# Layer 0's experts weighted per token after their last product on VectorE, and one of four banks of probabilities masked there by a minimum

## The edit

The weights are no longer turned, spread and multiplied in before the down product. The down product of an expert goes to a ring bank of its own, and VectorE then does, for each of four tiles of 128 tokens, `x = bank * weight + x` with the weight as a scalar for each partition (256 instructions of 128x128 in all). `wb`, `wT`, the turn of the weights, its copy and the steps that split the weights into three parts are gone, and so is the third 128x512 instruction of each expert. `ysum` now holds attention's output products alone; it is added to `x` before the last expert is. Of the four banks of probabilities of a half, GpSimd masks three; VectorE masks the fourth with one minimum against `keep`, which holds zero where masked and the largest float elsewhere. The place of some VectorE steps moves: `glu_fn(6)` ahead of `split_h`, and the sums of an expert follow its down product by some steps.

```diff
...
@@ -133,7 +132,9 @@
     def expert(b, e):
         add(b, ("gate", e), "glu_a", e + 1)
         add(b, ("up", e), "glu_b", e + 1)
-        add(b, ("wb", e), "glu_c", e + 1)
+
+    def down(b, e):
+        add(b, ("down", e), "weighted", NT * (e + 1))
 
     def q_jobs(b, a, heads):
         for h in heads:
@@ -174,12 +175,11 @@
                 add(b, ("scores", a, t), "probs_made", NT * a + t + 1)
             if a and more:
                 add(b + 1, "hT", "hT_copied", 1)
-            if a == 0 and b == 0:
-                add(0, "wT", "wT_copied", 1)
             expert(b, 4 * a)
             expert(b, 4 * a + 1)
             for w in range(2):
                 add(b, ("den", a, w), "rden_made", 2 * a + w + 1)
+            down(b, 4 * a)
             if a == 0:
                 q_jobs(b, 1, range(HH))
                 spread_jobs(b, a)
@@ -188,14 +188,17 @@
             else:
                 expert(b, 6)
                 spread_jobs(b, a)
+            down(b, 4 * a + 1)
             pv_jobs(b, a)
             if a == 0:
                 add(b, ("maxT", 1), "maxT_copied", 2)
             expert(b, 4 * a + 3)
+            down(b, 4 * a + 2)
             if a == 0:
                 v_jobs(b, 1, range(NT))
-        if more:
-            q_jobs(b + 1, 0, range(Q_FIRST))
+            elif more:
+                q_jobs(b + 1, 0, range(Q_FIRST))
+            down(b, 4 * a + 3)
         if more:
             q_jobs(b + 1, 0, range(Q_FIRST, Q_SECOND))
         add(b, "x1T", "x1T_copied", 1)
...
@@ -633,10 +634,6 @@
                     mm = pe.matmul(z[:, NE * t:NE * (t + 1)], xT[:, P * t:P * (t + 1)], wr, start=True, stop=True)
                 mm.then_inc(sem["z_made"], 1)
 
-            def turn_weights(up, claim):
-                turn(claim("wT"), lambda t: wpx[:, 24 * t:24 * t + P], lambda t: pe.wait_ge(sem["route0"], up("route0", PER["route0"])) if t == 0 else None,
-                     BF16).then_inc(sem["wT_made"], 1)
-
             def turn_out1(up, claim):
                 turn(claim("ocT"), lambda t: o1v[:, t, :, :].rearrange("p h d -> p (h d)"),
                      lambda t: pe.wait_ge(sem["o1_ready"], up("o1_ready", NG)) if t == 0 else None).then_inc(sem["ocT_made"], 1)
@@ -700,15 +697,13 @@
                     three(o, [w[:, e, :] for w in wg], [m[:, :] for m in xTs]).then_inc(sem["gate_made"], 1)
                     o = claim(("up", e))
                     three(o, [w[:, e, :] for w in wu], [m[:, :] for m in xTs]).then_inc(sem["up_made"], 1)
-                    o = claim(("wb", e))
-                    pe.wait_ge(sem["wT_copied"], up("wT_copied", 1))
-                    pe.matmul(o, selw[:, e, :], wT[:, :], start=True, stop=True).then_inc(sem["wb_made"], 1)
 
                 def down0(e):
-                    pe.wait_ge(sem["glu_c"], up("glu_c", e + 1))
-                    if e == 0 and b:
-                        pe.wait_ge(sem["out_ready"], up("out_ready", 0))
-                    add_product(glc[:, e % 2, :], wd[:, e, :], e == 0, e == NE - 1).then_inc(sem["down0_added"], 1)
+                    o = claim(("down", e))
+                    pe.wait_ge(sem["glu_b"], up("glu_b", e + 1))
+                    for t in range(NT):
+                        mm = pe.matmul(o[:, P * t:P * (t + 1)], glc[:, e % 2, P * t:P * (t + 1)], wd[:, e, :], start=True, stop=True)
+                    mm.then_inc(sem["down0_made"], 1)
 
                 def down1(e):
                     pe.wait_ge(sem["gelu_made"], up("gelu_made", e + 1))
@@ -716,7 +711,10 @@
 
                 def out0(a, c):
                     pe.wait_ge(sem["oT_made"], up("oT_made", CH * a + c + 1))
-                    add_product(oT[:, c % 2, :], wo0[:, CH * a + c, :], False, False).then_inc(sem["out0_added"], 1)
+                    n = CH * a + c
+                    if n == 0 and b:
+                        pe.wait_ge(sem["out_ready"], up("out_ready", 0))
+                    add_product(oT[:, c % 2, :], wo0[:, n, :], n == 0, n == 2 * CH - 1).then_inc(sem["out0_added"], 1)
 
                 def spreads0(a):
                     pe.wait_ge(sem["rden_made"], up("rden_made", 2 * (a + 1)))
@@ -782,7 +780,6 @@
                     if a == 0 and b:
                         add_out1(up_last)
                     if a == 0 and b == 0:
-                        turn_weights(up, claim)
                         pe.wait_ge(s_const, 5)
                         pe.wait_ge(s_split, 3)
                         pe.wait_ge(loads["layer0"], 16 * 7)
@@ -796,7 +793,8 @@
                             k = P * t + SEG * w
                             pe.matmul(sums[w][32 * t:32 * t + 32, 0:SEG], epm[:, :], ppm[:, k:k + SEG], start=True, stop=False,
                                       skip_group_check=True)
-                    pe.wait_ge(sem["probs_masked"], up("probs_masked", 8 * (a + 1)))
+                    pe.wait_ge(sem["probs_masked"], up("probs_masked", 6 * (a + 1)))
+                    pe.wait_ge(sem["probs_cut"], up("probs_cut", a + 1))
                     for h in range(HH):
                         for t in range(NT):
                             for w in range(2):
...
@@ -1187,9 +1182,9 @@
                 up, up_next, more = upto(b), upto(b + 1), b + 1 < BATCH
 
                 for a in range(2):
-                    for t in range(NT):
+                    for t in range(NT - 1):
                         for w in range(2):
-                            n = 2 * (NT * a + t) + w + 1
+                            n = 2 * ((NT - 1) * a + t) + w + 1
                             pool.wait_ge(sem["probs_made"], up("probs_made", NT * a + t + 1))
                             if n > 1:
 
@@ -1198,9 +1193,9 @@
                             pool.affine_select(out=block_, in_=block_, compare_op=ALU.is_ge, fill=0.0, base=0,
                                                pattern=[[0, HH], [1, SEG]], channel_multiplier=-1).then_inc(sem["probs_masked"], 1)
                     if a == 0 and more:
-                        pool.wait_ge(sem["probs_masked"], up("probs_masked", 8))
+                        pool.wait_ge(sem["probs_masked"], up("probs_masked", 6))
                         scales0(up_next)
-                pool.wait_ge(sem["probs_masked"], up("probs_masked", 16))
+                pool.wait_ge(sem["probs_masked"], up("probs_masked", 12))
 
                 pool.wait_ge(sem["pv_made"], up("pv_made", 2 * CH))
                 pool.memset(v1[:, :, :, :], 0.0).then_inc(sem["v1_filled"], 1)
...
@@ -1363,19 +1359,10 @@
                 step(up, "route0", dve.reciprocal(T[9], T[8]))
                 step(up, "route0", dve.tensor_tensor(R[11], R[10], wide(T[9]), ALU.mult))
 
-            def route_parts(up):
+            def route_scale(up):
 
                 step(up, "route0", dve.tensor_scalar(R[12], R[11], 0.5, None, ALU.mult))
-                step(up, "route0", dve.tensor_copy(wp[:, :, 0:NE], R[12]))
-                step(up, "route0", dve.tensor_tensor(R[13], R[12], wp[:, :, 0:NE], ALU.subtract))
-                step(up, "route0", dve.tensor_copy(wp[:, :, NE:2 * NE], R[13]))
-                step(up, "route0", dve.tensor_tensor(wp[:, :, 2 * NE:3 * NE], R[13], wp[:, :, NE:2 * NE], ALU.subtract))
                 assert count["route0"] == PER["route0"], count
-
-            def copy_weights(b):
-                up = upto(b)
-                dve.wait_ge(sem["wT_made"], up("wT_made", 1))
-                dve.tensor_copy(wT[0:24, :], bank(b, "wT").bitcast(BF16)[0:24, 0:S]).then_inc(sem["wT_copied"], 1)
 
             def add_output(up):
                 dve.wait_ge(sem["out1_added"], up("out1_added", 1))
...
@@ -1449,16 +1436,27 @@
 
                     dve.wait_ge(sem["tanh_made"], up("tanh_made", e + 1))
                     if e:
-                        dve.wait_ge(sem["glu_c"], up("glu_c", e))
+                        dve.wait_ge(sem["glu_b"], up("glu_b", e))
                     dve.scalar_tensor_tensor(glu[:, :], act[:, e % 2, :], 1.0, bank(b, ("gate", e)), ALU.add, ALU.mult).then_inc(sem["glu_a"], 1)
                     dve.wait_ge(sem["up_made"], up("up_made", e + 1))
                     dve.wait_ge(sem["glu_a"], up("glu_a", e + 1))
-                    dve.tensor_tensor(glu[:, :], glu[:, :], bank(b, ("up", e)), ALU.mult).then_inc(sem["glu_b"], 1)
-                    dve.wait_ge(sem["glu_b"], up("glu_b", e + 1))
                     if e >= 2:
-                        dve.wait_ge(sem["down0_added"], up("down0_added", e - 1))
-                    dve.wait_ge(sem["wb_made"], up("wb_made", e + 1))
-                    dve.tensor_tensor(glc[:, e % 2, :], glu[:, :], bank(b, ("wb", e)), ALU.mult).then_inc(sem["glu_c"], 1)
+                        dve.wait_ge(sem["down0_made"], up("down0_made", e - 1))
+                    dve.tensor_tensor(glc[:, e % 2, :], glu[:, :], bank(b, ("up", e)), ALU.mult).then_inc(sem["glu_b"], 1)
+
+                def weighted(e):
+
+                    dve.wait_ge(sem["down0_made"], up("down0_made", e + 1))
```

(75 more changed lines are left out.)

## The computation

```python
xn = _layernorm(x)
x = x + _L0_attn_ref(xn, ...) + _L0_ffn_ref(xn, ...)
xn = _layernorm(x)
x = x + _L1_attn_ref(xn, ...) + _L1_ffn_ref(xn, ...)

def _L0_attn_ref(x, gamma, w_qkv, w_out, pm_k, pm_v):
    ...
    mask = (kj < 0) | (qi >= kj)          # causal inside each segment of 64
    sim = jnp.where(mask, sim, -jnp.inf)
    attn = jax.nn.softmax(sim, axis=-1)
    ...

def _L0_ffn_ref(x, Wg, Wu, Wd, Wr, temperature):
    ...
    weights = _routing_weights(x, Wr, temperature)    # (B, T, 8)
    gate = jnp.einsum('btd,edi->beti', x, Wg)
    up = jnp.einsum('btd,edi->beti', x, Wu)
    h = jax.nn.silu(gate) * up
    e_out = jnp.einsum('beti,eid->betd', h, Wd)
    out = jnp.einsum('bte,betd->btd', weights, e_out)
    return out
```

## Baseline

| | |
|---|---|
| time, median of 3 runs | 1191.04 us |
| time of the profiled execution | 1187.31 us |
| its span in the profile | 1185.2 us |
| PE, matmul | 1093.9 us busy, 92%, 14608 instructions |
| DVE | 770.6 us busy, 65%, 1820 instructions |
| ACT | 562.0 us busy, 47%, 1033 instructions |
| POOL | 255.2 us busy, 22%, 568 instructions |
| chain that ended last | PE 65%, DVE 15%, POOL 6%, DMA 4%, issue 4%, ACT 4% |
| mean granted clock of TensorE | 0.99 |

### Its profile

How to read it: one execution, slowest core, us unless ns; L and a number is a source line. 1 busy time by engine, 2 the same in 40 slices (tenths; PEclk the granted TensorE clock), 3 DMA queues, 4 the chain that set the end, 5 groups by cost and what they waited for, 6 DMA issues and landing times.

```text
span 1185.2 us, 34527 instructions
## 1 busy us (share of the span) xinstructions
PE 1093.9 (92%) x14608; PEld 769.1 (65%) x14608; DVE 770.6 (65%) x1820; ACT 562.0 (47%) x1033; POOL 255.2 (22%) x568
## 2 busy tenths in 40 slices
PE   5799999998999999999999999999999999999887
PEld 4577746776477764777557774677746777477653
DVE  7756776567765676646865578656776567753573
ACT  5434465253643547335563455634465254643235
POOL 1211043110422014220240203411043111412013
PEclk9899999999999999999999999999999999999898
DMA  7000310013000220003010030100310003000120
GB/s 288 21 4 2 95 26 20 4 34 63 25 21 4 71 40 12 21 2 94 17 30 3 2 94 17 30 3 2 95 26 20 4 22 76 16 21 3 62 47 11
DMA packets 34669, 42.96 MB, mean 36 GB/s; under 512 B 3562, under 2 KB 29170, under 8 KB 34482
## 3 DMA queue, kind: packets, MB, share of 16 engines
q1 hardware_dynamic: 34516, 40.76, 12.7%
HBM read 25.54 MB, written 15.20 MB: 34 GB/s over the span
## 4 chain that ended last, share of the span: by engine, by line
PE 65%; DVE 15%; POOL 6%; DMA 4%; issue 4%; ACT 4%; SPq 0%; POOLq 0%; DVEq 0%; ACTq 0%
PE banks L570 12%; DVE mx L1575 7%; PE banks L922 6%; PE banks L554 6%; PE banks L555 5%; PE banks L556 5%; POOL big L1198 5%; PE banks L906 4%; PE banks L894 4%; PE banks L563 3%; PE banks L776 3%; PE banks L748 3%; PE banks L804 2%; DMA KS<-scratch 2%; PE banks L891 2%
## 5 line engine op out<-in xcount | busy, mean ns | idle before, releaser
L1575 DVE TENSOR_REDUCE mx<-banks 128x1 f32<-128x384 f32 (+3 forms) x352 | 204.9, 633 | 80.1 <-PE banks L894 79.1
L1139 ACT ACTIVATE big<-banks 128x512 f32<-128x512 f32 (+1 forms) x352 | 177.3, 559 | 101.6 <-PE banks L906 99.1
L1217 POOL TENSOR_SCALAR_AFFINE_SELECT big<-big 128x128 f32<-128x128 f32 (+2 forms) x352 | 122.5, 348 | 430.4 <-ACT big L1139 420.1
L969 ACT ACTIVATE big<-banks 128x512 f32<-128x512 f32 x192 | 114.5, 598 | 149.1 <-PE banks L556 136.3
L1198 POOL TENSOR_SCALAR_AFFINE_SELECT big<-big 64x512 f32<-64x512 f32 x128 | 83.8, 655 | 326.8 <-ACT big L1056 312.3
L894 PE MATMUL banks<-KS,QS 96*128 96x384 bf16 (+3 forms) x512 | 117.8, 299 | 0.0
L906 PE MATMUL banks<-QS,KS 98*128 98x256 bf16 (+3 forms) x512 | 114.5, 300 | 2.9 <-DMA QS<-mrows 2.4
L1041 ACT ACTIVATE act<-banks 128x512 f32<-128x512 f32 x64 | 38.4, 600 | 141.5 <-PE banks L556 141.5
L922 PE MATMUL banks<-big 128*32 128x512 f32 (+3 forms) x1024 | 95.5, 445 | 7.6 <-POOL big L1217 7.2
L1469 DVE TENSOR_TENSOR oT<-banks,spread 128x512 f32<-128x512 f32 x64 | 42.8, 689 | 76.5 <-PE banks L570 46.5
L1113 ACT ACTIVATE act<-banks,small 128x512 f32<-128x512 f32 x64 | 44.0, 687 | 99.4 <-PE banks L556 99.4
(11 more groups left out here) (236 smaller groups left out, 2165.4 us busy)
## 6 DMA issues: line engine op xcount, KB each, us to landing
scratch<-big SPq DMA_DIRECT2D x16, 384.0 KB, 2.9
QS<-scratch SPq DMA_DIRECT2D x32, 192.0 KB, 4.0
KS<-scratch SPq DMA_DIRECT2D x32, 192.0 KB, 4.6
scratch<-big SPq DMA_DIRECT2D x16, 256.0 KB, 2.5
xin<-in_x SPq DMA_DIRECT2D x8, 256.0 KB, 2.8
x<-in_x SPq DMA_DIRECT2D x8, 256.0 KB, 3.1
scratch<-big SPq DMA_DIRECT2D x16, 128.0 KB, 2.4
out<-hn SPq DMA_DIRECT2D x8, 256.0 KB, 2.4
```

Source lines behind the costliest of these rows:

```text
L969: scalar.activation(dst, src, ACT.Copy).then_inc(sem[done], 1)
L1139: scalar.activation(ring[:, m % RING, 0:w * k], bank(b, ("scores1", m))[:, 0:w * k], ACT.Exp)\
L1217: pool.affine_select(out=block_, in_=block_, compare_op=ALU.is_ge, fill=0.0, base=0, pattern=[[0, k], [1, P]], channel_multiplier=-1).then ...
L1575: dve.reduce_max(mx1[:, 0, t, h0:h0 + k], bank(b, ("rough1", slot))[:, 0:w * k].rearrange("p (h k) -> p h k", h=k), AX)\
```

## Measured

New time over old: 0.985, so faster.

| | before | after |
|---|---|---|
| time, median of 4 runs | 1190.66 us | 1174.15 us (1172.51 to 1177.98) |
| ratio after to before | | 0.985, 95% interval 0.9817 to 0.9883 |
| span of the profiled execution | 1185.2 us | 1170.5 us |
| mean granted clock of TensorE in it | 0.990 | 0.981 |

The account below looks back on a forecast made before the run. The prediction took TensorE to bound layer 0. Savings of 14.7, 2.7 and nearly 12.5 us (together 30) less losses of 4 and 1 us gave 1191 - 30 + 5 = 1166 us, range 1156 to 1179 us.

Parts of the forecast that it names:

- 64 products step in 0.23 us each, 14.7 us.: On TensorE's chain in layer 0: the 64 spreading products removed save 0.23 us each, not 390 ns, 14.7 us in all.
- Nearly all 12.5 us of waiting for GpSimd go.: At the denominators: with two masks fewer GpSimd should be ready before TensorE, so nearly all 12.5 us of waiting go.
- The turn of the weights, half of eight transposes that take 0.68 us, is 0.34 us a batch, 2.7 us.: On TensorE: removing four of eight transposes that take 0.68 us saves 0.34 us in each of 8 batches, 2.7 us.
- The end of layer 0 gives 4 us back.: At the end of layer 0: VectorE's sums and addition stand in sequence, moments about 0.5 us later per batch, 4 us lost.
- The minimum fitted into idle time of VectorE: On VectorE: the minimum was claimed to fit where VectorE idles before the first gate; 16 minimums of 0.69 us, 11 us.
- 73 forecast: On VectorE: 256 instructions of 128x128 that read a bank, at 286 ns each, were claimed to take about 73 us.
- the way to the other side: Before the attention outputs: sums well over 0.4 us or queued put VectorE 1 to 2 us behind per half; about 1195 us.
- The forecast's own terms for VectorE: VectorE's work: about 73 us of sums and 11 us of minimums added, 44 us of multiplications gone, a rise of some 35 us.
- 1 us for small waits: Allowance of 1 us lost to small waits on banks and on VectorE before the attention outputs.

## Looking back

### Why the prediction was right, and its gain too large

The main cause of the outcome is the stretch between the first scores and the denominators of each half, where GpSimd's masks and TensorE's own products ran side by side. The masks ended last there, 0.54 us behind TensorE in half 1 and 1.05 us in half 2. In the two profiles these stretches shrink by 8.4 and 10.1 us over the kernel, 18.5 us, which is more than the whole difference of the spans (14.7 us). Four kernels tell the parts of the change from each other; the stretches are medians of batches 2 to 8, and the first three times were taken side by side:

| | half 1 | half 2 | time |
|---|---|---|---|
| neither part | 8.61 us | 8.61 us | 1192.7 us |
| only the experts' part (spreading products and third multiplication gone), all masks on GpSimd | 8.61 us | 8.61 us | 1187.1 us |
| only the minimum on VectorE, the experts as before | 8.00 us | 7.49 us | 1195.6 us |
| both | 7.54 us | 7.34 us | 1174.2 us (1190.7 us before) |

So ahead of the denominators the removed products bring nothing while the masks end last. The minimum brings the larger part alone, and the products add 0.46 and 0.15 us once it is there. That the minimum alone made the kernel slower comes from what stands behind: VectorE, still with a third multiplication for each expert, came 0.71 us late for the reciprocals of half 2, and TensorE's pauses grew in three batches, by 7.8 us with the half speed behind them.

- "64 products step in 0.23 us each, 14.7 us." The step was right: the same work put back cost 0.46 us for two products in three of the four stretches, 12 us in all by the trace. In the fourth, half 2 ahead of the denominators, GpSimd still ended last, and two products cost 0.15 us.
- "Nearly all 12.5 us of waiting for GpSimd go." 10.3 us went. GpSimd was to be ready before TensorE. It was in half 1; in half 2 TensorE still waits 2.2 us in all.
- "The turn of the weights, half of eight transposes that take 0.68 us, is 0.34 us a batch, 2.7 us." The eight are not alike: in the profile before, the four of the weights (bf16) took 0.23 us until the next ones (f32) began. From layer 1's first scores to the next batch's scores, where they stood, 0.25 us a batch went in undisturbed batches, and 1.1 us in all.
- "The end of layer 0 gives 4 us back." It gave back 2.0 us: 5.03 us and not 4.77 from the last normalization to the moments. The sums of experts 6 and 7 bring 2.3 us there. The third multiplication up to the down product (0.74 us) and that product up to the addition (1.20 us) left the way, as TensorE now does the last down product during expert 6's sums.
- The minimum fitted into idle time of VectorE, and the sums took 71.9 us for 73 forecast. That is near by luck: the price was taken as 286 ns each, and each lasts 344 ns, but they overlap, four in 1.12 us. So the way to the other side, sums of well over 0.4 us each ahead of the attention outputs, did not come about. The forecast's own terms for VectorE, 73 and 11 us more against 44 us less, make 40 us and not the 35 it names; 27.5 us were measured.

The measured gain is 16.5 us for a forecast of 25. The step that failed is the one that took every microsecond removed from TensorE as a microsecond of the kernel, with 1 us for small waits. Two losses had no term in it.

First, layer 1 starts 6.3 us later, counted from the turn of the normalized tokens. In three batches TensorE ran at half speed behind a wait for the tokens that had grown from 0.36 to 1.12 us, and the last four stores ahead of layer 1's keys began 1.3 to 1.5 us later there, 4.2 us in all. With that wait filled by products that nobody reads, no half-speed stretch stood behind the seven waits, the mean clock rose to 0.984 to 0.991 from 0.979 to 0.983, and the median was 1171.9 us. "TensorE: Matmul & The Clock Gate" of the Trainium skill, section "What's actually happening", says that a gate passes all or a part of the clock's pulses by how busy TensorE has lately been. The traces agree: half speed was seen after idle time, and went when the idle time was filled. The rest are waits for the keys, which come by DMA through memory: 7.4 us of them before, 9.6 us after, 11.9 us with the tokens' wait filled. They are longer where a packet of instructions falls among these four stores. In the eight profiles (before, after and six variants of the two) the stores took 4.4 to 4.9 us from the first issue to the last landing in the 26 batches without such a packet within 4.5 us, and 4.8 to 6.1 us in the 38 with one. Before the change three of eight batches had one, after it five, with the wait filled seven. That is a coincidence in time, seen 64 times; no kernel was built to test it. The packets also hide what the half speed cost: with the wait filled layer 1's start lost 3.7 us for 6.3, only 2.6 us less.

Second, TensorE makes pauses in which it waits for no other engine. After 60 us the profile of before has 3.4 us of them in five places, the longest 1.10 us; that of after 5.4 us, the longest 1.75 and 2.05 us, each with a half-speed stretch behind. They cost 3.5 us in batch 3 (17.49 us from the denominators of half 2 to the last normalization, where undisturbed batches take 13.96) and 3.85 us in batch 8 (32.16 for 28.31). They explain why the 32 removed products behind the denominators, worth 7.4 us, show as 3.0 us. Their likely cause is in the profiles' DMA records: every one of the 36 pauses of 0.4 us or more after 42 us, in eight profiles, ends 2.2 to 2.9 us after the start of a 16 KB packet on the queue that carries instructions, and such a packet comes every 10 us on average. They show most in the sums of probabilities, where TensorE goes from one product to the next in 10 ns. With TensorE's program as before and only the minimum added, three of these pauses, at the same instructions, grew from 1.10, 0.64 and 0.66 to 1.76, 2.05 and 1.83 us: the wait for GpSimd of 0.54 us just ahead had covered part of the time that the packet takes. They hang on the place in the program: products added in front left the batches alike and moved the pauses elsewhere, at about the same total. "Runtime: NRT & Kernel Launch" of the Trainium skill, section "Instruction fetch mechanics", describes instructions as streamed in blocks of 256 by the sequencer's own DMA queue, with the cost of a boundary mostly hidden. The traces agree: some 116 packets bring about five pauses in a profile, but at up to 2.05 us they are not all hidden.

### What to carry to other kernels

When two engines end a stretch within a microsecond of each other, price the work removed from each against the other: here the cut on the engine that ended first gave nothing in the stretch until the other was cut, and the pair gave the kernel more than the sum. Before taking a removed wait as a gain, ask what it covered, here the arrival of TensorE's own instructions and, through that, its clock. Where an engine stands still and no other engine is named, look at the packets of the instruction queue before calling it unexplained. An engine that arrives earlier at a chain it doesn't own only waits longer, and a TensorE that waits longer can run slower behind it.

### What the runs showed that was not expected

- TensorE stood still for up to 2.05 us within a run of 128 short products (64x64 by 64x32, 10 ns from one to the next), and went on 2.2 to 2.9 us after the start of a packet on the instruction queue. In the kernel before, pauses came at weight loads 4103, 7740 and 11377 of its program; in the kernel after at 4731 and 8366, and shorter ones at 3101 and 6737; with the filled wait at 4733, 8369 and 12005. The distance is 3635 to 3637 each time, although a batch has 1822 of them before and 1810 after. Why these places among some 116 packets is open.
- A stretch at half speed followed three of seven equal waits of 1.12 us in one profile, and none of seven waits of 0.36 us before.
- The minimum of 128x512 that VectorE takes from SBUF lasted 787 ns beside GpSimd's masks, where VectorE's other instructions of that size took 690, and GpSimd's masks lasted 703 ns on average, from 655.
- The 86 small products added ahead of the first scores, all of one 64x64 operand pair into one place of a bank, are 172 matmuls in the trace and took 10.2 us, 60 ns for each matmul, where 64 matmuls of the same shape in the scores take 1.16 us, 18 ns each. What makes the difference was not tried.
